# Moving the rescaling of the forget gate from ScalarE to VectorE in the last three sweeps of an LSTM kernel

### Which function is being tuned?

```python
xW = jnp.einsum('ntd,dg->ntg', x, Wx) + b
def step(carry, xw_t):
    prev_h, prev_c = carry
    a = xw_t + prev_h @ Wh
    i = jax.nn.sigmoid(a[:, :Hd])
    f = jax.nn.sigmoid(a[:, Hd:2 * Hd])
    o = jax.nn.sigmoid(a[:, 2 * Hd:3 * Hd])
    g = jnp.tanh(a[:, 3 * Hd:])
    next_c = f * prev_c + i * g
    next_h = o * jnp.tanh(next_c)
    return ((next_h, next_c), next_h)
...
x = x + hs
```

### Which lines change?

`act_forget`, a ScalarE activation (Copy with scale and bias), becomes `dve_forget`, a VectorE `tensor_scalar` with multiply and add. It stands on VectorE directly behind the product of the same unit; the scan waits for the same semaphore as before. This holds for the four units of sweeps 10, 11 and 12, and for the loop of further sweeps behind the flag.

```diff
-    def act_forget(act, s, m, b, c):
-        act.wait_ge(s.gate_done[b][c], 2 * m + 2)
-        nc.scalar.activation(forget[c][:, span(b)], gate_of(gates, b, c, F), ACT.Copy, scale=0.5,
-                             bias=0.5).then_inc(s.forget_made[b][c], 1)
-
...
+
+    def dve_forget(dve, s, m, b, c):
+        dve.wait_ge(s.gate_done[b][c], 2 * m + 2)
+        nc.vector.tensor_scalar(out=forget[c][:, span(b)], in0=gate_of(gates, b, c, F), scalar1=0.5, scalar2=0.5,
+                                op0=ALU.mult, op1=ALU.add).then_inc(s.forget_made[b][c], 1)
...
                     act_tanh_cell(act, main, m, b, c, m < CHEAP, m >= BY_TANH)
-                if following and following[0] >= BY_TANH:
-                    act_forget(act, main, *following)
...
                     act_gates(act, more, 0, b, c, False, True)
-                    act_forget(act, more, 0, b, c)
...
                     dve_product(dve, main, *following, following[0] < CHEAP, following[0] >= BY_TANH)
+                if following and following[0] >= BY_TANH:
+                    dve_forget(dve, main, *following)
...
                     dve_product(dve, more, 0, b, c, False, True)
+                    dve_forget(dve, more, 0, b, c)
```

### What did one profiled run look like?

One profiled execution on the slowest core, in us unless ns is written; L12 is line 12 of the kernel. 1 busy time (PEld: TensorE's weight loads), 2 busy tenths in 40 slices (PEclk: granted clock), 3 DMA queues, 4 the chain that ended last, 5 costly groups with the idle time before them and its releaser, 6 DMA issues.

```text
span 119.5 us, 1825 instructions; the slowest of 8 cores (118.5 to 119.5 us)
## 1 busy us (share of the span) xinstructions
PE 92.1 (77%) x618; PEld 66.5 (56%) x618; DVE 93.3 (78%) x237; ACT 83.9 (70%) x186; POOL 6.0 (5%) x26
## 2 busy tenths in 40 slices
PE   5769999993986666776888975657998866799970
PEld 1357868872654343445666744334777644546960
DVE  0620336469899999999999999999999999918752
ACT  4270248556888888888889888866889999962040
POOL 6200370000000000000000000000000000000000
PEclk9999999999599999999999999995899999999998
DMA  2889200000000000000000000000000000000022
GB/s 77 190 205 331 78 0 0 5 0 0 0 5 0 0 0 0 5 0 0 0 0 0 0 5 0 0 0 3 0 0 5 0 0 0 3 0 0 5 88 88
DMA packets 3803, 3.27 MB, mean 27 GB/s; under 512 B 457, under 2 KB 3537, under 8 KB 3794
## 3 DMA queue, kind: packets, MB, share of 16 engines
q1 hardware_dynamic: 3778, 3.15, 8.9%
q10 hardware_dynamic: 16, 0.00, 0.0%
HBM read 2.63 MB, written 0.52 MB: 26 GB/s over the span
## 4 chain that ended last, share of the span: by engine, by line
DVE 38%; PE 31%; ACT 20%; issue 4%; DMA 4%; SPq 1%; DVEq 0%
DVE cell L400 15%; PE Z L740 14%; PE Z L256 8%; ACT gates L351 7%; DVE product L388 6%; ACT gates L345 5%; PE Z L291 4%; DMA wx<-Wx 4%; ACT gates L348 4%; DVE H L414 4%; DVE H_int L410 3%; DVE delta L439 2%; ACT tanh_cell L361 2%; PE Z L305 2%; ACT forget L356 2%
## 5 line engine op out<-in xcount | busy, mean ns | idle before, releaser
L256 PE MATMUL Z<-delta,wh_round 128*128 128x256 f16 x352 | 48.9, 286 | 18.2 <-DVE delta L426 7.3
L256 PEld LDWEIGHTS Z<-delta,wh_round 128*128 128x128 f16 x352 | 33.0, 101 | 32.8 <-DVE delta L426 11.8
L351 ACT ACTIVATE gates<-Z 128x768 f16<-128x768 f32 (+1 forms) x40 | 32.5, 812 | 4.0 <-PE Z L740 3.9
L345 ACT ACTIVATE gates<-Z 128x256 f32<-128x256 f32 (+1 forms) x52 | 19.9, 383 | 6.4 <-PE Z L256 5.5
L740 PE MATMUL Z<-xT,wx 128*128 128x256 f32 x64 | 17.4, 436 | 2.0 <-DMA wx<-Wx 2.0
L388 DVE TENSOR_TENSOR product<-gates 128x256 f16<-128x256 f16 (+1 forms) x40 | 13.6, 341 | 6.4 <-ACT gates L351 5.8
L740 PEld LDWEIGHTS Z<-xT,wx 128*128 128x128 f32 x64 | 14.0, 222 | 5.1 <-issue 2.7
L361 ACT ACTIVATE tanh_cell<-cell 128x256 f32<-128x256 f32 x28 | 11.7, 419 | 5.0 <-DVE cell L400 4.5
L400 DVE TENSOR_TENSOR_SCAN cell<-gates,cell,product 128x256 f32<-128x256 f16 (+1 forms) x20 | 14.9, 744 | 0.0
L400 DVE TENSOR_TENSOR_SCAN cell<-gates,product 128x256 f32<-128x256 f16 (+1 forms) x20 | 13.7, 682 | 0.0
L361 ACT ACTIVATE tanh<-cell 128x256 f16<-128x256 f32 x24 | 10.0, 415 | 2.7 <-DVE cell L400 2.0
(11 more groups left out here) (76 smaller groups left out, 90.2 us busy)
## 6 DMA issues: line engine op xcount, KB each, us to landing
wx<-Wx SPq DMA_DIRECT2D x4, 256.0 KB, 5.3
wh<-Wh SPq DMA_DIRECT2D x2, 512.0 KB, 7.7
x_rows<-x SPq DMA_DIRECT2D x2, 256.0 KB, 5.2
out<-y_rows SPq DMA_DIRECT2D x1, 256.0 KB, 2.2
out<-y_rows SPq DMA_DIRECT2D x2, 128.0 KB, 1.8
b_rows<-b ACTq DMA_DIRECT2D x1, 4.0 KB
h0T<-h SPq DMA_DIRECT2D x1, 1.0 KB, 8.0
b_flat<-b SPq DMA_DIRECT2D x1, 4.0 KB
```

What stands on the lines that cost most here:

```text
L256: mm = nc.tensor.matmul(z_of(b, target, g), gate_w(w, k, g, target), moved, start=False, stop=True, skip_group_check=True)
L345: nc.scalar.activation(gate_of(tiles, b, c, G), z_of(b, c, G), ACT.Tanh, scale=DOWN).then_inc(s.gate_done[b][c], 1)
L351: nc.scalar.activation(gate_of(tiles, b, c, I, 3), z_of(b, c, I, 3), ACT.Sigmoid, scale=DOWN).then_inc(s.gate_done[b][c], 1)
```

### What were the times without the change?

| | before |
|---|---|
| median of 3 runs | 122.14 us |
| the profiled execution's own time | 121.25 us |
| its span on the slowest core (core 5) | 119.5 us |
| VectorE (DVE) busy | 93.3 us, 78% |
| TensorE matmul (PE) busy | 92.1 us, 77% |
| ScalarE (ACT) busy | 83.9 us, 70% |
| chain that ended last, by engine | DVE 38%, PE 31%, ACT 20% |
| forget gate on ScalarE (L356) | 12 instructions, 417 ns each |

### Faster or slower?

Run time went up by 1.2%.

After the change the kernel takes 123.3 us (median of 9 runs, 123.02 to 124.23) against 122.11 us before (median of 9, 121.69 to 122.74). The ratio is 1.0123 with a 95% interval of 1.0094 to 1.0153, so the change costs about 1.5 us by the ratio and 1.2 us by the medians.

A forecast was written before the change was run, and what follows sets the result against it. It took VectorE, nearly full in sweeps 10 and 11, to bound the kernel until TensorE's final run. Nine steps of 0.14 add 1.26 us, closed gaps return 0.35: 0.9 us slower, 123.05 us, range 122.3 to 124.1.

The forecast's parts named there:

- VectorE's queue sets the pace in sweeps 10 and 11: Sweeps 10 and 11: VectorE's own steps take 1.61 to 1.66 us per unit, with scans about 1.65 us apart.
- mostly idle time: ScalarE, per unit: removing 0.30 us mostly leaves it idle, because VectorE cannot run a unit in less than about 1.63.
- nine of the twelve forget gates: Before the last delta releasing TensorE's final matmuls: nine forget gates count, 1.26 us more; VectorE has room for the other three.
- 0.14 us for one step: VectorE's added operation: a tensor_scalar of 0.22 us, less about 0.08 overlap, advances the queue by about 0.14 us.
- 0.35 us for gaps ahead of the products: VectorE, before some products: gaps of about 0.09 us, closed by a faster ScalarE, give back some 0.35 us.
- Its rival: Most units: ScalarE's serial steps set the pace; nine of 0.30 us removed would end at about 121.3 us; no separate chance.

### Why was the prediction right?

The prediction was 123.05 us with a range of 122.3 to 124.1, and the time was 123.3. The main cause is the one that it named: VectorE's queue sets the pace in sweeps 10 and 11, and one more instruction on it costs its step in every unit. From the first product of sweep 10 to the last delta of sweep 11 the trace shows 14.55 us before and 16.04 after, 1.49 us more, and the same within 0.02 us on every core; a second forget gate of the same kind lengthened this stretch by another 1.82 us. The total came closer than the parts: the forecast was 0.9 us more, the medians say 1.2 and the stretch 1.49. These last two agree within the noise of the runs (the ratio's interval is 1.1 to 1.9 us), so part of the closeness is luck. Point by point:

- It said that taking the 0.30 us activation from ScalarE gives it mostly idle time. Right, and more so than forecast: with the forget gate taken from ScalarE and not put on VectorE, so that the scan uses the tanh without rescaling, the kernel took 121.94 us, ratio to before 1.0029 (0.9989 to 1.0068), and this stretch 14.53 us, so the relief alone is worth nothing. With the activation put back beside the one on VectorE the stretch stayed at 16.04 us.
- It counted nine of the twelve forget gates, those before the last delta that releases TensorE's final run. Right: behind that delta the span needs 16.49 us after and 16.52 before, so the other three are hidden.
- It took 0.14 us for one step, from an instruction of 0.22 us less an overlap of 0.08. This term was mis-sized: the forget gate lasts 0.284 us and its step is 0.20. The instruction it was read from has 16 bits on both sides, and the forget gate 32. The same operation in 16 bits, added as a second one, lasted 0.22 us and lengthened the stretch by 1.22 us, 0.135 each. Nine times 0.06 us is 0.54 us too little, and this is nearly all of the 0.58 us that the forecast lacks against the 1.49 us of the trace.
- It gave back 0.35 us for gaps ahead of the products "which a faster ScalarE closes". This reason failed, and that the size fits nevertheless is luck. The size: nine steps of the forget gate are 1.83 us in the trace after, and less 1.49 this leaves 0.34; the trace before shows four gaps, with 0.42, 0.36, 0.41 and 0.35 us from delta to product where 0.31 to 0.32 is the step, some 0.28 us together, and the remaining 0.06 is spread in hundredths over the other steps. The cause: the gap is what is left of a round trip from a delta through TensorE's matmuls and ScalarE's gates to the second product behind that delta, 2.00 us from start to start, while VectorE's own steps between them took 1.90. With a lighter ScalarE alone the gaps stayed (again 0.42, 0.36, 0.42 and 0.36), because the gates that end this trip start 0.43 us behind the first matmul with ScalarE's forget gate and without it; without it ScalarE was idle ahead of them, four times for 1.4 us in sum. The new instruction fills the gap by itself: 2.11 us of work between the two ends.
- Its rival, ScalarE's serial steps setting the pace with 121.3 us, would have needed the kernel without the rescaling on either engine to be clearly faster. It was not: 121.94 us, against 122.08 of the kernel before beside it.

On the width of the data the Trainium skill, "VectorE: DVE Perf Modes", section "The perf-mode tier table", says that tensor_scalar reaches four results per cycle on 16-bit data in SBUF and two on 32-bit, and tensor_tensor no more than one on 32-bit. Its section "The TRN2 errata — SBUF-src ops pay a fixed extra latency per instruction" gives 58 cycles plus the elements divided by the results per cycle, at 0.96 GHz. The estimate from this for 256 elements is 0.127 us in 16 bits, 0.194 in 32, and 0.327 for a 32-bit operation on two tensors. The steps measured here agree, 0.135, 0.20 and, for the products of sweeps 6 to 9, 0.33 to 0.34 us; the durations do not (0.22, 0.28, 0.42).

### What carries over to other kernels?

On a full VectorE queue an instruction costs its step, the distance between starts; take it from an instruction of the same kind, shape and width of data, since 16 and 32 bits differed here by half (0.135 and 0.20 us). Moving work from one engine to another pays only if the relieved engine is the one that sets the pace and the other has slack. Here ScalarE looked full but didn't set the pace: VectorE's own 1.90 us and the loop of 2.00 us through TensorE did, so 2.7 us of relief bought nothing, and the work landed on the engine that did. A busy engine whose instruction starts at a constant distance behind another engine's, whatever work it has in between, as the gates here 0.43 us behind the first matmul, is waiting, even if the view of waits lists nothing. If an instruction must be added to a full queue, put another one between it and its reader on the same engine (here this saved 0.18 to 0.19 us per unit).

### What did the runs show of the hardware?

- A VectorE instruction that waits for the semaphore of the one directly ahead of it started 0.09 us behind that one's end, instead of 0.08 us before it; over nine units this was 1.73 us.
- The granted TensorE clock fell to 0.50 (1.2 GHz) on some cores in every kernel here. Between 80 and 87 us, behind a part in which TensorE computed for 1.05 us and idled for 0.87 to 1.04 in turn, it did so on two to five of the eight cores: before the change on cores 1 and 5, after it on cores 1, 4 and 5. Core 0 before the change idled just as long (1.04, 0.93 and 0.87 us) and kept 1.00.
- In sweeps 10 and 11 it fell only where the units were longer. TensorE's idle times between two units, and the cores that fell from 88 us on: 0.67 to 0.80 us after the change, none; 0.80 to 0.94 with a second forget gate of 16 bits, two of eight; 0.87 to 0.99 with the forget gate directly ahead of the scan, seven; 0.87 to 1.00 with a second one of 32 bits, all eight. That the longer idle times bring the clock down fits all of these, but no run isolates it.
- What it costs: in these three kernels the part behind the last delta took 16.42 to 16.53 us on the cores whose clock was at 1.00 there, and 17.23 to 18.20 on the cores where the low clock met TensorE's own final run. With two forget gates of 32 bits the last four units' eight matmuls took 1.05 us each time until the clock fell, and then 1.72. On core 0 the low clock was at 107 to 110 us, and its span was 124.4 us; on core 6 it was over by 104 us, before TensorE's final run began, and its span was 121.5 us. The table of windows of core 6:

```profile
100.00:102.00 2.00, 1.47 (x8) 0.72 (x6) 2.00 (x7) 0.82 (x2) 0.00 (x0) 0.50 0.00 0
102.00:104.00 2.00, 1.83 (x12) 1.08 (x10) 2.00 (x7) 1.91 (x5) 0.00 (x0) 0.69 0.00 0
```
